# Selecting one chunk of gathered rows by one-hot matmuls instead of by indirect DMA

### What is the reference?

```python
h = (x_flat @ W_gat).reshape(M, HEADS, NUM_EXPERTS)
a_src = (h * att_src).sum(-1)
a_dst = (h * att_dst).sum(-1)
e = jax.nn.leaky_relu(a_src[src] + a_dst[dst], negative_slope=0.2)
e_max = jax.ops.segment_max(e, dst, num_segments=M)
ee = jnp.exp(e - e_max[dst])
denom = jax.ops.segment_sum(ee, dst, num_segments=M)
alpha = ee / (denom[dst] + 1e-16)
msg = h[src] * alpha[:, :, None]
agg = jax.ops.segment_sum(msg, dst, num_segments=M)
...
for ei in range(NUM_EXPERTS):
    g = jnp.where(topk_i == ei, w, 0.0).sum(-1)
    hh = jax.nn.gelu(x @ W1[ei] + b1[ei], approximate=False)
    out = out + g[..., None] * (hh @ W2[ei] + b2[ei])
```

### Which lines change?

Chunk 14 (the fifteenth) is no longer gathered; POOL gathers the 15 others through the same five buffers. The table is loaded to the chip (128 rows per partition) and transposed once by ACT. A row index is split into its upper and its lower seven bits. For each of the 128 columns of the chunk, PE spreads the 128 upper digits over all partitions (a bf16 matmul of ones with a diagonal), DVE compares them with the partition number to a one-hot matrix, and PE multiplies that with the table in five f32 matmuls of 512 columns each. DVE multiplies each of the five results with the one-hot of the lower digit (one scalar_tensor_tensor from PSUM) and then sums over 128 entries with one tensor_reduce of 128x2560. The five results and the spread digits go through two PSUM banks by turns. The columns are done in the program order of DVE after the scans of chunks 4 to 13, 13 each (11 after the last), and on PE three or four after each feed-forward tile. To free two banks, the output of the feed-forward network has one PSUM buffer instead of two.

```diff
@@ -141,6 +141,9 @@
 EARLY_SCATTERS = 72
 ZEROS = 2048
 SCANS_FIRST = 3
+PICKED = 14
+GATHERED = [c for c in range(NFC) if c != PICKED]
+PICK_FROM, PICK_COLS = 4, 13
 EXPS_AFTER = tuple(4 * (c - 3) for c in range(15)) + (49,)
 STATE = 2 * GHEADS + GH
 ZT = 512
@@ -1682,9 +1685,9 @@
             pool.indirect_dma_start(out=b_dram, out_offset=bass.IndirectOffsetOnAxis(ap=keep.posi[:, 1, t:t + 1], axis=0),
                                     in_=keep.node_dst[:, t, :], in_offset=None,
                                     bounds_check=EDGES - 1, oob_is_err=False).then_inc(self.b_placed, 16)
-        for c in range(NFC):
-            s = c % AHEAD
-            pool.wait_ge(self.edge_in[s], (c // AHEAD + 1) * 16)
+        for i in range(len(GATHERED)):
+            s = i % AHEAD
+            pool.wait_ge(self.edge_in[s], (i // AHEAD + 1) * 16)
             for f in range(FC):
                 pool.indirect_dma_start(out=self.row[s][:, f, :], out_offset=None, in_=table_dram[0:NODES],
                                         in_offset=bass.IndirectOffsetOnAxis(ap=keep.edge[s][:, 0, f:f + 1].bitcast(I32), axis=0)
@@ -1704,8 +1707,9 @@
         state_view = state_dram.rearrange("(p k f) c -> k p f c", p=128, f=FC)
         sp.wait_ge(self.scanned, c + 1)
         sp.dma_start(state_view[c], self.state[c % 2][:]).then_inc(self.state_out[c % 2], 16)
-        if c + AHEAD < NFC:
-            sp.dma_start(self.keep.edge[c % AHEAD][:], edge_dram[c + AHEAD]).then_inc(self.edge_in[c % AHEAD], 16)
+        if c != PICKED and GATHERED.index(c) + AHEAD < len(GATHERED):
+            i = GATHERED.index(c) + AHEAD
+            sp.dma_start(self.keep.edge[i % AHEAD][:], edge_dram[GATHERED[i]]).then_inc(self.edge_in[i % AHEAD], 16)
         if c + 2 < NFC:
             sp.dma_start(self.bsrc[c % 2][:], b_view[c + 2]).then_inc(self.b_in[c % 2], 16)
 
@@ -1717,19 +1721,30 @@
         self.link = Link(dve, self.step)
 
     def scans(self, dve, c):
-        s, par, used = c % AHEAD, c % 2, c // 2
-        edge, row, b, bsrc, state = self.keep.edge, self.row, self.b, self.bsrc, self.state
+        par, used = c % 2, c // 2
+        if c == PICKED:
+            edge, row = self.pick.edge, self.pick.row
+        else:
+            i = GATHERED.index(c)
+            edge, row = self.keep.edge[i % AHEAD], self.row[i % AHEAD]
+        b, bsrc, state = self.b, self.bsrc, self.state
         e0, e1, drop, weight, part, done = self.e0, self.e1, self.drop, self.weight, self.part, self.link
-        same, lim, lim2 = edge[s][:, 3, :], edge[s][:, 1, :], edge[s][:, 2, :]
+        same, lim, lim2 = edge[:, 3, :], edge[:, 1, :], edge[:, 2, :]
         st, last = state[par], state[1 - par][:, FC - 1, :]
-        dve.wait_ge(self.edge_in[s], (c // AHEAD + 1) * 16)
+        if c == PICKED:
+            dve.wait_ge(self.pick.edge_in, 48)
+        else:
+            dve.wait_ge(self.edge_in[i % AHEAD], (i // AHEAD + 1) * 16)
         dve.wait_ge(self.b_in[par], (used + 1) * 16)
         wait(dve, self.scanned, c)
         for h in range(GHEADS):
             m = dve.tensor_tensor_scan(b[par][:, :, h], same, bsrc[par][:, :, h], b[1 - par][:, FC - 1, h:h + 1], ALU.mult, ALU.add)
         done(m)
-        dve.wait_ge(self.rows_in[s], (c // AHEAD + 1) * (16 * FC))
-        done(dve.tensor_tensor(e0[:], row[s][:, :, GH:ROW], b[par][:], ALU.add))
+        if c == PICKED:
+            dve.wait_ge(self.pick.summed, FC)
+        else:
+            dve.wait_ge(self.rows_in[i % AHEAD], (i // AHEAD + 1) * (16 * FC))
+        done(dve.tensor_tensor(e0[:], row[:, :, GH:ROW], b[par][:], ALU.add))
         done(dve.scalar_tensor_tensor(e1[:], e0[:], 0.2, e0[:], ALU.mult, ALU.max))
         wait(dve, self.state_out[par], used * 16)
         for h in range(GHEADS):
@@ -1745,7 +1760,7 @@
             dve.tensor_tensor_scan(st[:, :, GHEADS + h], weight[:, 0, :, h], weight[:, 1, :, h],
                                    last[:, GHEADS + h:GHEADS + h + 1], ALU.mult, ALU.add)
         done(dve.tensor_tensor(part[:].rearrange("p f (h e) -> p f h e", e=EXPERTS),
-                               row[s][:, :, 0:GH].rearrange("p f (h e) -> p f h e", e=EXPERTS),
+                               row[:, :, 0:GH].rearrange("p f (h e) -> p f h e", e=EXPERTS),
                                weight[:, 1].unsqueeze(3).to_broadcast([128, FC, GHEADS, EXPERTS]), ALU.mult))
         for k in range(GH):
             n = 2 * GHEADS + k
@@ -1758,7 +1773,106 @@
         act.activation(self.weight[:], self.drop[:], ACT.Exp).then_inc(self.exped, 1)
 
 
-def ffn_part(nc, block, sem, edge, io, table_over, z_dram, b_dram, edge_dram, state_dram, y_dram):
+class Pick:
+    PIECES = 5
+
+    def __init__(self, nc, ctx, sem, ident):
+        sb = lambda name, shape, dt=F32: ctx.enter_context(nc.sbuf_tensor("p_" + name, shape, dt))
+        self.edge = sb("edge", [128, 4, FC]); self.row = sb("row", [128, FC, ROW])
+        self.table = sb("table", [128, ROW, 128]); self.product = sb("product", [128, ROW, 128])
+        self.digits = sb("digits", [128, 2, FC], I32); self.high = sb("high", [128, FC]); self.low = sb("low", [128, FC])
+        self.iota = sb("iota", [128, 128]); self.index = sb("index", [128, 1]); self.ident = ident
+        self.ones = sb("ones", [128, 128], BF16)
+        self.diag = [sb(f"diag{i}", [128, 128], BF16) for i in range(2)]
+        self.hot = [sb(f"hot{i}", [128, 128]) for i in range(2)]
+        self.bank = [ctx.enter_context(nc.psum_tensor(f"p_bank{i}", [128, 512], F32)) for i in range(2)]
+        self.edge_in = sem("p_edge_in"); self.table_in = sem("p_table_in");
+        self.turned = sem("p_turned"); self.ones_set = sem("p_ones_set"); self.digit_set = sem("p_digit_set")
+        self.spread = sem("p_spread"); self.filled = sem("p_filled"); self.used = sem("p_used"); self.summed = sem("p_summed")
+        self.column = {c: range((c - PICK_FROM) * PICK_COLS, min(FC, (c - PICK_FROM + 1) * PICK_COLS)) for c in range(PICK_FROM, PICKED)}
+        self.piece = {}
+        order = [("hot", 0)]
+        for f in range(FC):
+            order += [("hot", f + 1)] * (f + 1 < FC) + [(i, f) for i in range(self.PIECES)]
+        for k, at in enumerate(order):
+            self.piece[at] = k
+
+    def load(self, sp, io, table_dram, edge_dram):
...
+
+    def turn_table(self, act):
+        act.wait_ge(self.table_in, 16)
+        act.activation(self.table[:], self.product[:].rearrange("p a b -> p (a b)").rearrange("p (j c) -> p c j", c=ROW), ACT.Copy)\
+           .then_inc(self.turned, 1)
+
+    def begin(self, dve):
+        dve.memset(self.ones[:], 1.0).then_inc(self.ones_set, 1)
+        dve.wait_ge(self.edge_in, 48)
+        source = self.edge[:, 0, :].bitcast(I32)
+        dve.tensor_scalar(self.digits[:, 0, :], source, 7, None, ALU.logical_shift_right).then_inc(self.digit_set, 1)
+        dve.tensor_scalar(self.digits[:, 1, :], source, 127, None, ALU.bitwise_and).then_inc(self.digit_set, 1)
+        dve.wait_ge(self.digit_set, 2)
+        dve.tensor_copy(self.high[:], self.digits[:, 0, :]).then_inc(self.digit_set, 1)
+        dve.tensor_copy(self.low[:], self.digits[:, 1, :]).then_inc(self.digit_set, 1)
+        dve.wait_ge(self.digit_set, 4)
+        self.diagonal(dve, 0)
+        self.diagonal(dve, 1)
+        self.mark(dve, 0)
+        dve.wait_ge(self.turned, 1)
+
+    def diagonal(self, dve, f):
+        dve.tensor_scalar(self.diag[f % 2][:], self.ident[:], self.high[:, f:f + 1], None, ALU.mult).then_inc(self.spread, 1)
+
+    def mark(self, dve, f):
+        k = self.piece["hot", f]
+        dve.wait_ge(self.filled, k + 1)
+        dve.tensor_scalar(self.hot[f % 2][:], self.bank[k % 2][:, 0:128], self.index[:], None, ALU.is_equal).then_inc(self.used, 1)
+
+    def select(self, dve, f):
+        if f + 1 < FC:
+            self.mark(dve, f + 1)
+        if f + 2 < FC:
+            self.diagonal(dve, f + 2)
+        wait(dve, self.summed, f)
+        for i in range(self.PIECES):
+            k = self.piece[i, f]
+            dve.wait_ge(self.filled, k + 1)
+            dve.scalar_tensor_tensor(self.product[:, 4 * i:4 * i + 4, :], self.iota[:].unsqueeze(1).to_broadcast([128, 4, 128]), self.low[:, f:f + 1],
+                                     self.bank[k % 2][:].rearrange("p (c j) -> p c j", j=128), ALU.is_equal, ALU.mult).then_inc(self.used, 1)
+        dve.wait_ge(self.used, self.piece[self.PIECES - 1, f] + 1)
+        dve.tensor_reduce(self.row[:, f, :], self.product[:], AX.X, ALU.add).then_inc(self.summed, 1)
+
+    def spread_index(self, pe, f):
+        k = self.piece["hot", f]
+        pe.wait_ge(self.spread, f + 1)
+        wait(pe, self.used, k - 1)
+        pe.matmul(self.bank[k % 2][:, 0:128], self.ones[:], self.diag[f % 2][:], start=True, stop=True).then_inc(self.filled, 1)
+
+    def start(self, pe):
+        pe.wait_ge(self.ones_set, 1)
+        self.spread_index(pe, 0)
+        pe.wait_ge(self.turned, 1)
+
+    def fetch(self, pe, f):
+        if f + 1 < FC:
```

(44 more changed lines are left out.)

### What did one profiled run look like?

How to read it: one execution, slowest core, us unless ns; L and a number is a source line. 1 busy time by engine, 2 the same in 40 slices (tenths; PEclk the granted TensorE clock), 3 DMA queues, 4 the chain that set the end, 5 groups by cost and what they waited for, 6 DMA issues and landing times. The chain is left out here.

```text
span 4977.0 us, 46017 instructions
## 1 busy us (share of the span) xinstructions
PE 2563.1 (52%) x13822; PEld 1739.2 (35%) x13822; DVE 2430.5 (49%) x3771; ACT 1518.0 (30%) x5770; POOL 2645.9 (53%) x2507
## 2 busy tenths in 40 slices
PE   5877778775999964884893622202220222022032
PEld 2444444445888862443882401000000000000022
DVE  6987779885899853452687301100110011001187
ACT  1333333334888821333682311101110111011000
POOL 1011110123720056677777777777777777777474
PEclk8777778766999956765796666656665666566555
DMA  4687877877544343763453322112220211111244
GB/s 92 106 119 124 116 102 121 112 82 102 115 110 101 89 128 50 104 96 71 102 109 91 80 45 46 46 9 45 46 46 9 45 44 44 9 43 44 62 149 150
DMA packets 561627, 398.74 MB, mean 80 GB/s; under 512 B 371620, under 2 KB 485452, under 8 KB 558180
## 3 DMA queue, kind: packets, MB, share of 16 engines
q1 hardware_dynamic: 357656, 241.70, 20.2%
q10 hardware_dynamic: 97931, 114.22, 12.6%
q0 software_dynamic: 105792, 39.88, 9.2%
HBM read 249.71 MB, written 160.83 MB: 82 GB/s over the span
## 5 line engine op out<-in xcount | busy, mean ns | idle before, releaser
L1689 POOL DMA_INDIRECT e_row<-scratch_table,k_edge x2048 | 2029.4, 991 | 685.8 <-issue 685.8
L1843 PE MATMUL f_psY<-f_hid,f_w 128*128 128x512 f32 x392 | 206.7, 676 | 1380.7 <-ACT f_hid L1804 1380.7
L1732 DVE TENSOR_TENSOR e_e<-e_row,e_b 128x512 f32<-128x512 f32 x16 | 11.2, 703 | 1673.6 <-DMA e_row<-scratch_table,k_edge 1673.4
L406 POOL DMA_DIRECT2D scratch_vwin<-scratch_vpad x50 | 140.0, 2805 | 948.0 <-DMA scratch_vpad<-v_c 540.7
L1843 PEld LDWEIGHTS f_psY<-f_hid,f_w 128*128 128x128 f32 x392 | 80.2, 216 | 1504.9 <-issue 1496.4
L544 PE MATMUL psH_c<-h_c,c_w 128*128 128x448 f32 x1008 | 529.5, 618 | 8.5 <-ACT h_c L667 4.8
L1138 ACT ACTIVATE prob_a<-psS_a,low_a 128x100 f32<-128x100 f32 x1568 | 512.5, 371 | 63.9 <-DVE low_a L1177 63.3
L1758 ACT ACTIVATE e_weight<-e_drop 128x1024 f32<-128x1024 f32 x16 | 16.9, 1056 | 1571.9 <-DVE e_drop L1741 1571.8
L566 PE MATMUL psE_c<-stack_c,c_w 75*128 75x448 bf16 x896 | 360.4, 448 | 236.6 <-DVE acc_c L898 211.8
L1061 PE MATMUL psS_a<-keys_a,q_exp_a 84*128 84x100 f32 x3136 | 417.1, 287 | 116.5 <-DMA keys_a<-in_kfeat 94.1
L898 DVE SCALAR_TENSOR_TENSOR acc_c<-psE_c,acc_c 128x896 f32<-128x896 f32 x392 | 425.0, 1084 | 83.4 <-PE psE_c L566 79.5
(11 more groups left out here) (289 smaller groups left out, 4828.8 us busy)
## 6 DMA issues: line engine op xcount, KB each, us to landing
stack_c<-scratch_parts_c ACTq DMA_DIRECT2D x504, 112.0 KB
val_a<-scratch_vwin SPq DMA_DIRECT2D x112, 350.0 KB
e_row<-scratch_table,k_edge POOLq DMA_INDIRECT x2048, 2.4
scratch_y<-f_y ACTq DMA_DIRECT2D x49, 512.0 KB, 2.8
scratch_state<-e_state SPq DMA_DIRECT2D x16, 1536.0 KB, 6.3
g_y<-scratch_y SPq DMA_DIRECT2D x24, 1024.0 KB, 7.5
scratch_parts_c<-h2p_c ACTq DMA_DIRECT2D x56, 336.0 KB, 8.2
keys_a<-scratch_kpad SPq DMA_DIRECT2D x112, 155.0 KB
```

Source lines behind the costliest of these rows:

```text
L406: eng.dma_start(vwin_dram[image0 + n, :, kx], bass.AP(rows.tensor, rows.offset + kx * C, [[PW * C, PH], [QCOLS * C, BLOCKS], [1, C]])).the ...
L1689: pool.indirect_dma_start(out=self.row[s][:, f, :], out_offset=None, in_=table_dram[0:NODES], in_offset=bass.IndirectOffsetOnAxis(ap=keep. ...
L1843: m = pe.matmul(psY[par][:, e // 2, :], w2[:, e, :], hid[e][:], start=e % 2 == 0, stop=e % 2 == 1)
```

### What were the times without the change?

| | |
|---|---|
| Median of 3 runs | 4969.48 us (4968.93 to 4972.28) |
| Profiled execution, its own time | 4978.76 us |
| Profiled execution, span | 4977.0 us |
| PE busy | 2563.1 us (52%) |
| DVE busy | 2430.5 us (49%) |
| ACT busy | 1518.0 us (30%) |
| POOL busy | 2645.9 us (53%) |
| The row gathers on POOL (line 1689), 2048 of them | 2029.4 us busy, 685.8 us of issue between them |
| Mean clock granted to PE | 0.694 of full |

### Faster or slower?

New time over old: 0.9704, so faster.

| | before | after |
|---|---|---|
| Median | 4970.88 us (4 runs, 4968.93 to 4972.88) | 4828.24 us (4 runs, 4813.03 to 4831.72) |
| Profiled execution, its own time | 4978.76 us | 4831.72 us |
| Profiled execution, span | 4977.0 us | 4829.9 us |
| First scan step of the last chunk (its rows have landed) | 4677.13 us | 4510.80 us |
| From there to the end of the span | 299.9 us | 319.1 us |

The ratio is 0.9704 with a 95% interval of 0.9678 to 0.9731: the kernel is 143 us faster. The last rows land 166.3 us earlier, the time of one chunk's gathers, and the part behind them is 19.2 us longer; 166.3 - 19.2 is the 147.1 us by which the spans differ.

A forecast was written before the change was run, and what follows sets the result against it. Selection at 184 us a chunk was to overtake the 166 us gathers: 2849 + 9 x 184 + 20 + 115 + 27 = 4667, some 52 more to 4719 against 4694 before, 25 us lost, 4994; predicted 4990, range 4805 to 5160.

The forecast's parts named there:

- The gathers set the pace before, 166 us a chunk, and one less is worth 166 us.: Gathered chunks: DVE idles 148 us of each until rows land; one chunk less gives about 4805 us if selection keeps up.
- The selection must fit with a chunk's scans and four tiles into 166 us, or the delay adds up from chunk to chunk.: DVE and PE between dependent scans: 13 columns, scans of about 17 us and four feed-forward tiles must finish in 166 us.
- A batch of 13 columns with its scans and tiles takes 184 us, over the 166.: Selection on DVE and PE, per chunk: scans 20, columns 137 and tiles 27 us make 184 us; slower overall, chance 0.50.
- The 0.69 and the 2.8: DVE's prices in a column: about 0.69 us for a product of 512, about 2.8 us for the reduce of 2560.
- PE falls to the half clock in the selection, and only the unbroken tiles lift it.: PE's clock in the columns: busy 57% at full clock and 79% at half, it loses the full clock; only tiles lift it.
- the 10.5 us: Forecast time of one selection column on DVE and PE, mixed between 8.2 us at full clock and 11.5 at half.
- the forecast's own prices: Selection costs assumed: a column 8.2 us at full clock, 11.5 at half; a tile inside the batch 9; scans 20.
- If PE keeps its full clock a chunk takes 147 us, the gathers stay the limit, and the time is about 4815 us.: Strongest rival, on PE's clock in the selection: 147 us a chunk, about 4815 us in all; faster had chance 0.44.
- the late tiles: Feed-forward tiles still due after the last batch: with two scans some 52 us, from 4667 to 4719 us.
- the branch where the selection is too slow: Main case: 184 us a chunk on DVE and PE, delay adding up, 25 us lost, 4994 us; slower had chance 0.50.

### Why was the prediction wrong?

The prediction was 4990 us in a range of 4805 to 5160, with slower (0.50) a little likelier than faster (0.44). The kernel took 4828 us: inside the range, on the other side.

**The gathers set the pace before, 166 us a chunk, and one less is worth 166 us.** Right, and this is the main cause of the measured outcome: the last rows landed at 4510.8 instead of 4677.1 us. With the selection left out altogether the chunks were 166.4 us apart, with the selection added to all 16 gathered chunks 166.1 us, and that kernel took the time of the one before (ratio 1.0007, 0.9988 to 1.0026). POOL gets through 128 gathers in 166 us whether DVE is busy 17 or 107 us of them.

**The selection must fit with a chunk's scans and four tiles into 166 us, or the delay adds up from chunk to chunk.** Right. A column is the selection of the rows for one of the 128 columns of the chunk, a batch the columns done between the scans of two chunks. With 16 columns a batch instead of 13 the chunks came 184.4 us apart, no wait for a DMA was left, and the kernel took 5004 us (one execution).

**A batch of 13 columns with its scans and tiles takes 184 us, over the 166.** This step failed, and it turned the sign. Measured, DVE was done 7 to 10 us before the next rows, so a batch with its scans took about 157 us. The terms: a column takes 9.05 us in the mean (88 columns without a tile between, 7.6 to 10.7) instead of 10.5, which is 19 of the 27 us; each of the three tiles inside a batch adds 6.9 us instead of 9, another 6 us; the scans with their wait, what is left of 157, took about 19 instead of 20. The prices of the single steps were near: 0.75 us for a product (0.69 forecast), 2.82 us for the reduce (2.8), and 7.9 us for the 33 columns at the full clock (8.2). The 0.69 and the 2.8 were not worked out in full: by the stated rate of 896 elements in 1091 ns alone a product would be 0.62 us, and five reduces of 681 ns are 3.4 us; a fixed part of each instruction makes the difference, and the prediction gave no figure for it.

**PE falls to the half clock in the selection, and only the unbroken tiles lift it.** This is the reason behind the column's size, and it is wrong. Over the 88 columns without a tile the mean granted clock was 0.85, that is the half clock for some 30% of the time ((1 - 0.85) / 0.5); the 10.5 us had put about 70% of it there ((10.5 - 8.2) / (11.5 - 8.2)). With the forecast's own prices and 30% a column would be 9.2 us and the batch 166.5 us, just the period (an estimate): the clock was the larger part of the miss, and the tiles' price (6 us less) and somewhat cheaper steps brought the rest. Four-microsecond stretches of columns alone show the clock go 0.58, 1.00, 0.78, 0.80, 1.00 with PE busy 52 to 100%: it dips after some pauses, as in the convolution, but is full again within about a column. The tiles were not what lifted it: the 30 columns with a tile between had 0.88, hardly more than the others, and in the last four tiles, where PE waits 1.9 us for ACT with one output buffer, it was 0.78. The forecast took two neighbouring stretches of 4 us of the convolution, with 64% and 75% busy, as what a steady loop gets, though in the same trace the clock was full again some ten microseconds later. The Trainium skill, in TensorE: Matmul & The Clock Gate, section Part 1: The HAM clock gate (the "warmup" mystery), says that the clock rises again after a short stretch of sustained work. The rises in the trace, within one column, agree with that.

**If PE keeps its full clock a chunk takes 147 us, the gathers stay the limit, and the time is about 4815 us.** The gathers did stay the limit, and the time was 13 us above that. But the condition was not met (0.82 over a whole chunk, and 157 us), so that the near hit is in part luck; and 20 us of scans, 13 columns of 8.2 and three tiles of 9 make 154 us, not 147. Missing was the end: the last rows land 166 us earlier, but the last four tiles do not end 166 us earlier. They start only after the last batch and the exponential of chunk 14, at about 4487 us, and start 10.9 to 12.2 us apart with one output buffer instead of 7.3. ACT's exponential of the last chunk stands behind them, and DVE waited 19.5 us for it instead of 1.1. With two tiles left out the wait was 1.1 us, the stretch from the last rows to the end 299.3 us instead of 319.1, and the kernel took 4813 us. With two output buffers for the last four tiles the wait was 3.9 us and that stretch 303.6 us, but the whole time stayed at 4828.5 us. In its profiled execution the last rows came 12 us later; why they did is open. The prediction had named the late tiles (52 us from the end of the last batch to the end of the last scans), but only in the branch where the selection is too slow; in the changed kernel that stretch took 67 us.

### What carries over to other kernels?

Work put into the idle time of other engines is free until it fills the period of the engine that sets the pace, and then its whole excess returns once per period: here 157 us of 166 cost nothing, 184 cost 18 us a chunk. A forecast that close to the edge hangs on the size of one term, so that term should be priced from several stretches of the trace. When the pacing work is made shorter, look at what ends just behind it in program order on the other engines: it becomes the next wait.

### What did the runs show of the hardware that was not expected?

- DVE's products (one operand in PSUM, one in SBUF) and reduces (one SBUF operand) did not slow POOL's gathers: 128 to 130 gathers in 166 us with DVE busy 17 or 107 us. A long DVE instruction with two SBUF operands does: beside the 2.26 us tensor_tensor of 128x2048 (line 1747 of the kernel before) one gather takes 2.96 us instead of 0.94:

```profile
4517.69 0.94 POOL L1689 DMA_INDIRECT e_row<-scratch_table,k_edge  x1 [0.30 <-issue]
...
4518.82 2.26 DVE L1747 TENSOR_TENSOR e_part<-e_row,e_weight 128x2048 f32<-128x2048 f32 x1
4518.94 2.96 POOL L1689 DMA_INDIRECT e_row<-scratch_table,k_edge  x1 [0.30 <-issue]
```

  The Trainium skill, SBUF — State Buffer, section SBUF: two separate sides, tells of a port pair that DVE and GpSimd share; a DVE instruction with two SBUF inputs holds it for its whole length against a GpSimd instruction that reads SBUF. The trace agrees for the products, the reduces and the 2.26 us instruction; beside 0.69 us ones with two SBUF operands gathers took 0.94 to 1.45 us.
- PE's granted clock returned from the half to the full within one column of the selection, with pauses of 0.7 to 1.9 us between its matmuls, and averaged 0.82 over a chunk in which PE was busy 113.4 of 166 us by the modelled ends.
- Kernels with the same gathers landed their last rows up to 12 us apart (4510.8 us in the changed kernel, 4513.8 with two tiles left out, 4516.8 without the selection, 4523.0 with two output buffers for the last tiles; one profiled execution each). No run shows why.
